# One fp32 product per head pair, in place of four fp16 products, in a gated cross-attention block

## The chip, the cores and the metric

The kernel runs on one core of a Trainium2 chip. The metric is the device time of one execution in microseconds. The profile is of one execution; its times are counted from the first instruction. PE is TensorE's matmuls, PEld its weight loads, DVE VectorE, ACT ScalarE, POOL GpSimd, SP the engine that issues most DMAs.

## The reference

The input is 128 sequences of 64 tokens with 128 channels, and a context of the same shape. Two blocks follow each other, each with a residual:

```python
x = x + tanh(g_xattn[0]) * xattn(layernorm(x), ctx)   # 16 heads of 8 channels, Tq = Tk = 64
x = x + tanh(g_ffn[0]) * ffn(layernorm(x))            # 128 -> 512 -> 128, relu
```

The attention projects q, k and v with biases, takes the softmax over the 64 keys of q·k/sqrt(8) for each head, multiplies with v and projects with Wo. In the second block a gate of 8 logits picks one of 8 experts for each token; the expert adds a low-rank term of rank 4 to the shared up-projection ahead of the relu. All inputs and outputs are fp32.

## The kernel before

**Tiling.** The 128 sequences are worked on in 16 groups of 8 sequences, which are four pairs (`NP` = 4) of two sequences; a pair fills the 128 partitions. The attention of a group is cut into eight units (`NU` = 8), u = 0 to 7: a unit is half of the heads of one pair, that is four head pairs. A unit has the following steps.

1. `guard_scores` (L1062) makes coarse scores with queries on the partitions, from the high halves alone, and `maxima` (L703) takes the maximum for each query. Once all eight units of a group have theirs, `guard_transpose` (L1069) turns the maxima of the group. This is the last thing that TensorE does for a group before it goes on with the next, and I use it as the beat of the loop.
2. `scores` (L1082, L1085) makes the scores with keys on the partitions, in two fp16 parts of k, and subtracts the guard by a product with a selection matrix. Two PSUM banks (`st_ps`) take turns.
3. `exps` (L508, L509) writes the exponentials of a unit twice, 128x512 each: `ph` in fp16 and `pf` in fp32. `low` (L761) on VectorE writes `pl` = `pf` - `ph` in fp16. Each has a ring of four buffers (`RING`).
4. `products` (L1101) multiplies with v. For each head pair the 128x128 exponentials are the weight, and V's 34 columns (two heads of 8 channels and a column of ones, for each of the two sequences) move through the array: four fp16 products, (ph, vh), (ph, vl), (pl, vh), (pl, vl), are summed in PSUM. The column of ones gives the sums of the softmax.
5. After each second unit `invert_sums` (L768) and `normalise` (L776) on VectorE take the result out of PSUM.

**V.** `project_v` (L1047) makes V of a group in fp32 products, `v_bias` (L743) adds the bias to give `vf` in fp32, `v_high` (L494) on ScalarE copies it to fp16 (`vh`), and `v_low` (L752) on VectorE makes the rest (`vl`). Both are block diagonal buffers, written in two halves of 64 partitions, with zeros and ones set once at the start (L924 to L929). `guard_scores` of unit 1 waits for `v_bias`, since V's PSUM bank is that of the guard scores.

**Order.** Each engine has its own program, written out by hand in a `body` for one group; semaphores join them. In the `body` for group i the engines also do the projections and guard scores of group i+1 (`ahead`), and the output projection, gate and feed-forward of group i-1 (`behind`). TensorE's order is at L1167 to L1234: turns of the old output, x and context (L1109, L1011, L1020), output projection (L1117), scores of units 0 and 1, projections of q and the first half of k (L1027), products 0 and 1, scores 2 and 3, the second half of k, V, turn of x2n (L1124), gate (L1132), up-projections (L1143) among scores and guard scores, products 2 and 3, scores 6 and 7, turn of the lora part (L1155), products 4 and 5, the rest of the up-projections, products 6 and 7 among guard scores, and the down projection (L1163). ScalarE's order is at L534 to L570 and VectorE's at L845 to L920. On VectorE q's parts (L710), `invert_sums` of units 0 and 1, q by head (L720) and k's low parts (L733) stand in this order; the first guard scores wait for the last of these, and the gate for the first half of L733. The transpose of the lora part waits for `lora_low` (L835), which stands behind `invert_sums` of units 2 and 3.

Bodies 0 and 1 stand by themselves, 2 to 13 run in a loop of three rounds of four, 14 stands by itself, and group 15 with all that remains is the tail (L1284 to L1329).

**fp32 matmuls.** The source has one call for each of them; the trace shows two instructions for each that is no transpose (the gate's 64 calls are 128 instructions of L1132).

Of the kernel before, what the change touches and what calls it, by code (L numbers as in the profile page):

```python
# [34 lines left out]
H, D = 16, 8  # L35
F, E, R = 512, 8, 4
P = 128
# [32 lines left out]
def build(nc, x, ctx_in, g_xattn, g_ffn, Wq, bq, Wkv, bkv, Wo, bo, gate_W, gate_b, wi_W, wi_b, wo_W, wo_b,  # L70
          lora_A, lora_B, row_masks, wo_rows, rank, out):
    with ExitStack() as ctx:
# [66 lines left out]
        vf = sb("vf", [P, NP, C])  # L139
        vh = sb("vh", [P, 2, NP, HP, 2, VW], F16)  # L140
        vl = sb("vl", [P, 2, NP, HP, 2, VW], F16)
        mx = sb("mx", [P, P], BF16)
        mT = sb("mT", [P, P], BF16)
        ph = sb("ph", [P, RING, 512], F16)
        pf = sb("pf", [P, RING, 512])
        pl = sb("pl", [P, RING, 512], F16)
# [74 lines left out]
        vf_ready = sem("vf_ready")  # L221
        vh_ready = sem("vh_ready")
        vl_ready = sem("vl_ready")
# [5 lines left out]
        ph_ready = sem("ph_ready")  # L229
        pf_ready = sem("pf_ready")  # L230
        pl_ready = sem("pl_ready")
# [202 lines left out]
        def _(act):  # L434
# [53 lines left out]
            def v_high(i, reused):  # L488
                act.wait_ge(vf_ready, i.n + 1)
                if reused:  # L490
                    act.wait_ge(pv_done, NU * (i.n - 1))
                for b in range(2):
                    rows = slice(64 * b, 64 * b + 64)
                    last = act.activation(vh[rows, i.parity, :, :, b, 0:2 * D],  # L494
                                          vf[rows, :, :].rearrange("r p (h d) -> r p h d", d=2 * D), ACT.Copy)
                last.then_inc(vh_ready, 1)

# [36 lines left out]
            def body(i, ahead, behind, ahead2, reused=True):  # L534
# [30 lines left out]
                if ahead:  # L565
                    v_high(i.next(), reused)
# [17 lines left out]
            act.wait_ge(buffers_set, 7)  # L584
# [3 lines left out]
            v_high(group(0), False)  # L588
# [54 lines left out]
        def _(dve):  # L643
# [102 lines left out]
            def v_low(i, reused):  # L746
                dve.wait_ge(vh_ready, i.n + 1)
                if reused:
                    dve.wait_ge(pv_done, NU * (i.n - 1))
                for b in range(2):  # L750
                    rows = slice(64 * b, 64 * b + 64)
                    last = dve.tensor_tensor(vl[rows, i.parity, :, :, b, 0:2 * D],  # L752
                                              vf[rows, :, :].rearrange("r p (h d) -> r p h d", d=2 * D),
                                              vh[rows, i.parity, :, :, b, 0:2 * D], ALU.subtract)
                last.then_inc(vl_ready, 1)

            def low(i, u, full):
                dve.wait_ge(pf_ready, NU * i.n + u + 1)
                if full or u >= RING:
                    dve.wait_ge(pv_done, NU * i.n + u + 1 - RING)  # L760
                dve.tensor_tensor(pl[:, u % RING, :], pf[:, u % RING, :], ph[:, u % RING, :], ALU.subtract) \  # L761
                    .then_inc(pl_ready, 1)
# [82 lines left out]
            def body(i, ahead, behind, ahead2, reused=True):  # L845
# [12 lines left out]
                low(i, 0, behind)  # L858
                low(i, 1, behind)
# [10 lines left out]
                if ahead:  # L870
                    v_bias(i.next())
                if behind:
                    best_logit(i.prev())
                low(i, 2, behind)
# [5 lines left out]
                low(i, 3, behind)  # L880
# [6 lines left out]
                low(i, 4, behind)  # L887
# [8 lines left out]
                low(i, 5, behind)  # L896
# [3 lines left out]
                low(i, 6, behind)  # L900
# [8 lines left out]
                low(i, 7, behind)  # L909
# [3 lines left out]
                if ahead:  # L913
                    v_low(i.next(), reused)
# [9 lines left out]
            for t in (kh, kl, vl, mx):  # L924
                dve.memset(t[:], 0.0).then_inc(buffers_set, 1)
            dve.memset(vh[:], 0.0).then_inc(buffers_set, 1)
            dve.wait_ge(buffers_set, 5)
            for b in range(2):
                dve.memset(vh[64 * b:64 * b + 64, :, :, :, b, 2 * D:VW], 1.0).then_inc(buffers_set, 1)  # L929
# [8 lines left out]
            v_bias(group(0))  # L938
            for u in range(NU):
                maxima(group(0), u)  # L940
            v_low(group(0), False)
# [16 lines left out]
            low(end, 0, True)  # L958
# [5 lines left out]
            low(end, 1, True)  # L964
            low(end, 2, True)
            invert_sums(end, 0)
            normalise(end, 0)
            low(end, 3, True)
            low(end, 4, True)
            invert_sums(end, 1)  # L970
            normalise(end, 1)
            low(end, 5, True)
            gate_logits(before)
            best_logit(before)
            low(end, 6, True)
# [9 lines left out]
            low(end, 7, True)  # L985
# [21 lines left out]
        def _(pe):  # L1007
# [43 lines left out]
            def guard_scores(i, u):  # L1051
# [4 lines left out]
                if u == 1:  # L1056
                    pe.wait_ge(vf_ready, i.n + 1)
# [31 lines left out]
            def products(i, u, full):  # L1089
                p = u // 2  # L1090
                if u == 0:
                    pe.wait_ge(vl_ready, i.n + 1)
                if u % 2 == 0 and (full or p >= 1):
                    pe.wait_ge(o_ready, NP * i.n + p)
                pe.wait_ge(pl_ready, NU * i.n + u + 1)
                for n in range(4):
                    hp = 4 * (u % 2) + n
                    to = o_ps[:, hp * 2 * VW:(hp + 1) * 2 * VW]
                    parts = [(a, v) for a in (ph, pl) for v in (vh, vl)]
                    for part, (a, v) in enumerate(parts):  # L1100
                        last = pe.matmul(to, a[:, u % RING, n * P:(n + 1) * P],  # L1101
# [260 lines left out]
```

## Time and profile before

| | |
|---|---|
| time of three runs | 576.19, 579.54, 581.37 us (median 579.54) |
| span of the profiled execution | 577.3 us (its own time is not listed) |
| TensorE, matmuls | 500.6 us busy (87%), 5666 instructions |
| TensorE, weight loads | 381.0 us (66%) |
| VectorE | 469.2 us (81%) |
| ScalarE | 386.0 us (67%) |
| GpSimd | 94.2 us (16%) |
| mean granted clock of TensorE | 0.950 |
| chain that ended last | PE 50%, DVE 19%, ACT 14%, issue 12% |

### The profile page before, as it was taken

What the parts mean: (1) busy time and instruction counts of PE and PEld (TensorE: products, weight loads), DVE (VectorE), ACT (ScalarE), POOL (GpSimd) and SP (SyncE); (2) the same over time, 40 slices, a digit from 0 to 9 for tenths busy, and PEclk for the clock granted to TensorE, in tenths of its full rate; (3) what the DMA queues carried; (4) which work ended last, traced back from release to release, by engine and by line L of the source; (5) the groups of instructions that cost most, each with busy time, mean ns of one, the idle gap of its engine ahead of it and who ended that gap; (6) DMA issues with size and microseconds to landing.
All of it is one profiled execution on the core that took longest, in us unless ns stands there. A gap on an engine that the chain in (4) does not pass through costs nothing.

```text
span 577.3 us, 15324 instructions
## 1 busy us (share of the span) xinstructions
PE 500.6 (87%) x5666; PEld 381.0 (66%) x5666; DVE 469.2 (81%) x1258; ACT 386.0 (67%) x779; POOL 94.2 (16%) x111
## 2 busy tenths in 40 slices
PE   3577789898998987999898989789898998989976
PEld 2455567676776765668676767567676776767653
DVE  6869698998889887698989889498998988798721
ACT  3666476868667675766768686376868766675722
POOL 7110110202020210202002020020202020110110
PEclk9798789999899989889998999789999998999989
DMA  7110000102010100101010010100101000000000
GB/s 155 30 57 1 19 20 28 31 2 57 2 48 9 39 19 23 40 2 37 22 37 19 3 55 3 41 20 21 37 2 56 3 20 2 20 1 20 2 18 19
DMA packets 34068, 15.03 MB, mean 26 GB/s; under 512 B 7956, under 2 KB 33856, under 8 KB 33984
## 3 DMA queue, kind: packets, MB, share of 16 engines
q1 hardware_dynamic: 31728, 13.61, 8.8%
q8 instruction: 49, 0.80, 0.6%
q10 hardware_dynamic: 2256, 0.33, 0.4%
q14 instruction: 35, 0.29, 0.2%
HBM read 9.74 MB, written 4.19 MB: 24 GB/s over the span
## 4 chain that ended last, share of the span: by engine, by line
PE 50%; DVE 19%; ACT 14%; issue 12%; POOL 3%; DMA 1%; ACTq 0%; DVEq 0%; POOLq 0%; SPq 0%
PE bank_e L1163 9%; ACT kh L482 7%; PE bank_d L1117 6%; PE o_ps L1101 5%; PE bank_d L1143 4%; PE st_ps L1082 4%; DVE kl L733 4%; ACT x2n L441 3%; PE bank_b L1062 3%; PE bank_c L1143 2%; POOL rstd L369 2%; PE bank_c L1132 2%; PE bank_a L1062 2%; DVE st L647 2%; PE st_ps L1085 2%
## 5 line engine op out<-in xcount | busy, mean ns | idle before, releaser
L508 ACT ACTIVATE ph<-st_ps 128x512 f16<-128x512 f32 x128 | 76.7, 600 | 74.6 <-PE st_ps L1085 74.6
L369 POOL TENSOR_TENSOR rstd<-var,half_power 128x4 f32<-128x4 f32 x32 | 38.2, 1193 | 444.9 <-DVE var L664 444.9
L761 DVE TENSOR_TENSOR pl<-pf,ph 128x512 f16<-128x512 f32 x128 | 86.7, 687 | 2.3 <-ACT pf L509 1.9
L509 ACT ACTIVATE pf<-st_ps 128x512 f32<-128x512 f32 x128 | 77.3, 604 | 0.0
L1082 PE MATMUL st_ps<-qm,kh 128*128 128x256 f16 x256 | 74.2, 290 | 0.3
L1085 PE MATMUL st_ps<-mT,pick 128*128 128x128 bf16 x512 | 74.0, 228 | 0.0
L1082 PE MATMUL st_ps<-qm,kl 128*128 128x256 f16 x256 | 73.9, 289 | 0.0
L1101 PE MATMUL o_ps<-vh,ph 128*128 128x34 f16 x512 | 58.4, 179 | 4.2 <-DVE pl L761 3.3
L1163 PE MATMUL bank_e<-wot,hid 128*128 128x128 f32 x512 | 60.7, 277 | 0.8 <-ACT hid L531 0.8
L1101 PEld LDWEIGHTS o_ps<-vh,ph 128*128 128x128 f16 x512 | 49.2, 96 | 16.8 <-issue 10.8
L1163 PEld LDWEIGHTS bank_e<-wot,hid 128*128 128x128 f32 x512 | 58.4, 192 | 1.9 <-ACT hid L531 1.5
L1085 PEld LDWEIGHTS st_ps<-mT,pick 128*128 128x128 bf16 x512 | 52.9, 103 | 8.9
L1101 PE MATMUL o_ps<-vl,ph 128*128 128x34 f16 x512 | 57.8, 177 | 0.0
L1101 PE MATMUL o_ps<-vh,pl 128*128 128x34 f16 x512 | 57.8, 177 | 0.0
L1101 PE MATMUL o_ps<-vl,pl 128*128 128x34 f16 x512 | 57.7, 177 | 0.0
L1101 PEld LDWEIGHTS o_ps<-vl,ph 128*128 128x128 f16 x512 | 49.3, 96 | 5.0 <-issue 5.0
L1101 PEld LDWEIGHTS o_ps<-vl,pl 128*128 128x128 f16 x512 | 49.0, 96 | 0.0
L1101 PEld LDWEIGHTS o_ps<-vh,pl 128*128 128x128 f16 x512 | 49.0, 96 | 0.0
L703 DVE TENSOR_REDUCE mx<-bank_a 128x8 bf16<-128x512 f32 x64 | 44.1, 689 | 2.8 <-PE bank_a L1062 1.3
L703 DVE TENSOR_REDUCE mx<-bank_b 128x8 bf16<-128x512 f32 x64 | 43.2, 675 | 1.5 <-PE bank_b L1062 0.6
L787 DVE TENSOR_TENSOR x<-bank_d,xb 128x512 f32<-128x512 f32 x16 | 11.1, 692 | 40.2 <-PE bank_d L1117 40.1
L1132 PE MATMUL bank_c<-gatew,x2nT 128*128 128x40 f32 x128 | 18.1, 293 | 28.1 <-ACT x2nT L520 28.0
(134 smaller groups left out, 1227.4 us busy)
## 6 DMA issues: line engine op xcount, KB each, us to landing
xt<-in_x SPq DMA_DIRECT2D x16, 256.0 KB, 2.9
ct<-in_ctx SPq DMA_DIRECT2D x16, 256.0 KB, 3.7
out<-ot SPq DMA_DIRECT2D x16, 256.0 KB, 2.5
wirows<-in_L_ffn_wi_W SPq DMA_DIRECT2D x1, 256.0 KB
worows<-in_L_ffn_wo_W SPq DMA_DIRECT2D x1, 256.0 KB
wq<-in_L_xattn_Wq ACTq DMA_DIRECT2D x2, 64.0 KB
wk<-in_L_xattn_Wkv ACTq DMA_DIRECT2D x2, 64.0 KB
perm<-in_wo_rows SPq DMA_DIRECT2D x1, 128.0 KB
```

The lines of the kernel that those rows point to most:

```text
L369: pool.tensor_tensor(to[:, :], var[:, :], half_power[:, :], ALU.pow).then_inc(done, 1)
L482: last = act.activation(kh[rows, i.parity, :, g, b, :], k_ps[half][rows, n * 256:(n + 1) * 256].rearrange("r (p s) -> r p s", p=NP), ACT.I ...
L508: act.activation(ph[:, u % RING, :], st_ps[u % 2][:, :], ACT.Exp, scale=SCALE).then_inc(ph_ready, 1)
L509: act.activation(pf[:, u % RING, :], st_ps[u % 2][:, :], ACT.Exp, scale=SCALE).then_inc(pf_ready, 1)
L703: dve.tensor_reduce(mx[:, 8 * u:8 * u + 8], s_ps[u % 2][:, :].rearrange("q (n k) -> q n k", k=S), AX_X, ALU.max, negate=True).then_inc(s_m ...
L761: dve.tensor_tensor(pl[:, u % RING, :], pf[:, u % RING, :], ph[:, u % RING, :], ALU.subtract) \
L1082: pe.matmul(to, k[:, i.parity, p, g, :, :].rearrange("r b k -> r (b k)"), q, start=(part == 0), stop=False, skip_group_check=True)
L1085: last = pe.matmul(to[:, jj * P:(jj + 1) * P], pick[:, p * HP + 2 * g + jj, :], mT[:, :], start=False, stop=True, skip_group_check=True)
L1101: last = pe.matmul(to, a[:, u % RING, n * P:(n + 1) * P], v[:, i.parity, p, hp, :, :].rearrange("k b w -> k (b w)"), start=(part == 0), st ...
L1117: last = pe.matmul(bank_d[64 * h:64 * h + 64, m * 2 * C:(m + 1) * 2 * C], oT[:, 2 * m + h, j, :], wohs[:, j].rearrange("r b c -> r (b c)") ...
L1143: pe.matmul(up_ps[f][:, :], wit[:, f * P:(f + 1) * P], x2nT[:, :], start=True, stop=False, skip_group_check=True)
L1163: last = pe.matmul(bank_e[:, p * P:(p + 1) * P], hid[:, f, p * P:(p + 1) * P], wot[:, f, :], start=(f == 0), stop=(f == NF - 1))
```

## The change

The exponentials are written once, in fp32, and V is kept in fp32 in one block diagonal buffer `vb`. `products` then issues one fp32 product for each head pair, in place of four fp16 ones. `low`, `v_high` and `v_low` are gone with their buffers and semaphores and with every call; `v_bias` writes `vb` itself, in two halves of 64 partitions, and takes over the wait for the products that last read that half of the buffer. `exps` waits for `pv_done` alone, `products` for `pf_ready` and, at unit 0, for `vb_ready`. At the start one buffer is set to zero in place of two. Everything else keeps its place.

```diff
@@ exps
-                    act.wait_ge(pl_ready, NU * i.n + u + 1 - RING)
-                act.activation(ph[:, u % RING, :], st_ps[u % 2][:, :], ACT.Exp, scale=SCALE).then_inc(ph_ready, 1)
                 act.activation(pf[:, u % RING, :], st_ps[u % 2][:, :], ACT.Exp, scale=SCALE).then_inc(pf_ready, 1)
@@ v_bias
-            def v_bias(i):
+            def v_bias(i, reused):
                 dve.wait_ge(v_done, i.n + 1)
-                dve.wait_ge(vl_ready, i.n)
-                dve.tensor_tensor(vf[:, :, :], bank_b[:, :].rearrange("k (p c) -> k p c", p=NP),
-                                  bvt[:, None, :].broadcast_to([P, NP, C]), ALU.add).then_inc(vf_ready, 1)
...
                 if reused:
                     dve.wait_ge(pv_done, NU * (i.n - 1))
                 for b in range(2):
                     rows = slice(64 * b, 64 * b + 64)
+                    last = dve.tensor_tensor(vb[rows, i.parity, :, :, b, 0:2 * D],
+                                             bank_b[rows, :].rearrange("k (p h d) -> k p h d", p=NP, d=2 * D),
+                                             bvt[rows, :].rearrange("k (h d) -> k h d", d=2 * D)[:, None]
+                                             .broadcast_to([64, NP, HP, 2 * D]), ALU.add)
+                last.then_inc(vb_ready, 1)
...
@@ guard_scores
                 if u == 1:
-                    pe.wait_ge(vf_ready, i.n + 1)
+                    pe.wait_ge(vb_ready, i.n + 1)
@@ products
-                    pe.wait_ge(vl_ready, i.n + 1)
+                    pe.wait_ge(vb_ready, i.n + 1)
...
-                pe.wait_ge(pl_ready, NU * i.n + u + 1)
+                pe.wait_ge(pf_ready, NU * i.n + u + 1)
                 for n in range(4):
                     hp = 4 * (u % 2) + n
                     to = o_ps[:, hp * 2 * VW:(hp + 1) * 2 * VW]
-                    parts = [(a, v) for a in (ph, pl) for v in (vh, vl)]
-                    for part, (a, v) in enumerate(parts):
-                        last = pe.matmul(to, a[:, u % RING, n * P:(n + 1) * P],
-                                         v[:, i.parity, p, hp, :, :].rearrange("k b w -> k (b w)"),
-                                         start=(part == 0), stop=(part == 3))
+                    last = pe.matmul(to, pf[:, u % RING, n * P:(n + 1) * P],
+                                     vb[:, i.parity, p, hp, :, :].rearrange("k b w -> k (b w)"),
+                                     start=True, stop=True)
                 last.then_inc(pv_done, 1)
```

## Rows read from the trace of the kernel before

**Rows 1.** Cores (span, mean granted clock), and the page's busy time.

```profile
core 0: 577.3 us, clock 0.950
...
PE 500.6 (87%) x5666; PEld 381.0 (66%) x5666; DVE 469.2 (81%) x1258; ACT 386.0 (67%) x779; POOL 94.2 (16%) x111
```

**Rows 2.** Groups by line, whole run: busy us, mean ns | idle before, releaser.

```profile
L761 DVE TENSOR_TENSOR pl<-pf,ph 128x512 f16<-128x512 f32 x128 | 86.7, 687 | 2.3 <-ACT pf L509 1.9
...
L508 ACT ACTIVATE ph<-st_ps 128x512 f16<-128x512 f32 x128 | 76.7, 600 | 74.6 <-PE st_ps L1085 74.6
...
L752 DVE TENSOR_TENSOR vl<-vf,vh 64x512 f16<-64x512 f32 x32 | 21.9, 686 | 3.6 <-ACT vh L494 3.3
L494 ACT ACTIVATE vh<-vf 64x512 f16<-64x512 f32 x32 | 20.9, 652 | 2.9 <-DVE vf L743 2.6
```

**Rows 3.** Source line L1069: ns min/median/max, first and last start us.

```profile
L1069 PE MATMUL bank_b<-identb,mx x16: 229/229/286, 32.7 to 528.7; 128*128 128x128 bf16 x16
```

**Rows 4.** Windows of one group: us, busy (instructions) by engine, clock, DMA.

```profile
core 0: us, PE busy (x) PEld busy (x) DVE busy (x) ACT busy (x) POOL busy (x), PEclk, DMA share, GB/s
400.93:415.36 14.43, 12.45 (x138) 9.20 (x138) 12.12 (x38) 11.81 (x26) 4.06 (x4) 1.00 0.20 56
415.36:417.21 1.85, 1.85 (x10) 1.28 (x11) 1.79 (x5) 1.83 (x4) 0.00 (x0) 1.00 0.03 9
417.21:432.54 15.33, 14.97 (x208) 12.06 (x206) 14.63 (x37) 10.10 (x19) 1.22 (x2) 1.00 0.01 2
```

**Rows 5.** Timeline (start us, us, ..., idle before), stretch A: ACT, DVE, PE.

```profile
406.80 0.62 ACT L509 ACTIVATE pf<-st_ps 128x512 f32<-128x512 f32 x1
407.28 1.04 ACT L470 ACTIVATE qlow<-bank_a,bqlow,masks 128x256 f16<-128x256 f32 x2
...
412.70 1.91 ACT L482 ACTIVATE kh<-bank_a,biasc 64x256 f16<-64x256 f32 x4
...
410.06 0.25 DVE L768 RECIPROCAL linv<-o_ps 128x16 f32<-128x16 f32 x1
...
414.71 1.98 DVE L733 SCALAR_TENSOR_TENSOR kl<-bank_a,biasc,kh 64x256 f16<-64x256 f32 x4 [0.17 <-ACT kh L482]
...
415.36 1.08 PE L1132 MATMUL bank_c<-gatew,x2nT 128*128 128x40 f32 x8 [1.98 <-ACT x2nT L520]
```

**Rows 6.** Timeline of PE: gate and products, V's projection, gate at half clock.

```profile
540.08 1.08 PE L1132 MATMUL bank_c<-gatew,x2nT 128*128 128x40 f32 x8
540.99 0.19 PE L1101 MATMUL o_ps<-vh,ph 128*128 128x34 f16 x1
...
541.80 0.27 PE L1082 MATMUL st_ps<-qm,kh 128*128 128x256 f16 x1
...
411.76 1.16 PE L1047 MATMUL bank_b<-wv,cT 128*128 128x128 f32 x8
412.75 0.62 PE L1124 MATMUL bank_d<-ident,x2n 128*128 128x128 f32 x4
...
559.96 1.93 PE L1132 MATMUL bank_c<-gatew,x2nT 128*128 128x40 f32 x8 [0.69 <-ACT x2nT L520]
561.69 2.05 PE L1143 MATMUL bank_d<-x2nT,wit 128*128 128x512 f32 x2
```

**Rows 7.** Timeline of stretch B: DVE, then PE.

```profile
416.82 0.68 DVE L743 TENSOR_TENSOR vf<-bank_b,bvt 128x512 f32<-128x512 f32 x1
...
422.01 0.39 PE L1062 MATMUL bank_a<-kh,qm 128*128 128x128 f16 x4
422.69 0.40 PE L1155 MATMUL bank_c<-ident,la 128*128 128x128 f16 x4 [0.29 <-DVE la L835]
...
427.52 0.38 PE L1062 MATMUL bank_a<-kh,qm 128*128 128x128 f16 x4
...
428.53 0.40 PE L1062 MATMUL bank_b<-kh,qm 128*128 128x128 f16 x4
```

**Rows 8.** Timeline, end of body 0; groups by line, the start's memset.

```profile
62.89 0.29 PE L1069 MATMUL bank_b<-identb,mx 128*128 128x128 bf16 x1 [3.23 <-DVE mx L703]
...
L926 DVE MEMSET vh<- 128x2176 f16 x1 | 1.9, 1872 | 0.4 <-issue 0.4
```

More of the change, by code:

```diff
@@ L220, in build @@
         v_done = sem("v_done")
-        vf_ready = sem("vf_ready")
-        vh_ready = sem("vh_ready")
-        vl_ready = sem("vl_ready")
+        vb_ready = sem("vb_ready")
         s_done = sem("s_done")
@@ L486, in k_high @@
                 last.then_inc(kh_ready, 1)
[L488 to L496, printed above, removed]
             def copy_mT(i):
@@ L564, in body @@
                     relu(i.prev(), 3)
-                if ahead:
-                    v_high(i.next(), reused)
                 if ahead2:
@@ L583, in _ @@
                 q_high(group(0), half)
-            act.wait_ge(buffers_set, 7)
+            act.wait_ge(buffers_set, 6)
             for half in range(2):
@@ L587, in _ @@
             ln1_apply(group(1))
-            v_high(group(0), False)
             act.wait_ge(late_loaded, ALL_LATE)
@@ L751, in v_low @@
                     rows = slice(64 * b, 64 * b + 64)
[L752 to L762, printed above, removed]
+                    last = dve.tensor_tensor(vb[rows, i.parity, :, :, b, 0:2 * D],
[3 more added lines that the diff above has]
+                last.then_inc(vb_ready, 1)
             heads_ps = o_ps[:, 0:HP * 2 * VW].rearrange("q (n w) -> q n w", w=VW)
@@ L857, in body @@
                     ln2_variance(i.prev())
-                low(i, 0, behind)
-                low(i, 1, behind)
                 if ahead:
@@ L870, in body @@
                 if ahead:
-                    v_bias(i.next())
+                    v_bias(i.next(), reused)
                 if behind:
                     best_logit(i.prev())
-                low(i, 2, behind)
                 if behind:
@@ L879, in body @@
                     by_rank(i.prev())
-                low(i, 3, behind)
                 if behind:
@@ L886, in body @@
                     one_hot(i.prev())
-                low(i, 4, behind)
                 if behind:
@@ L895, in body @@
                     lora_low(i.prev())
-                low(i, 5, behind)
                 if ahead:
@@ L899, in body @@
                     maxima(i.next(), 2)
-                low(i, 6, behind)
                 invert_sums(i, 2)
@@ L908, in body @@
                     maxima(i.next(), 4)
-                low(i, 7, behind)
                 if ahead:
@@ L913, in body @@
                 if ahead:
-                    v_low(i.next(), reused)
                     maxima(i.next(), 6)
@@ L922, in _ @@
             ln1_all(group(0))
-            for t in (kh, kl, vl, mx):
+            for t in (kh, kl, vb, mx):
                 dve.memset(t[:], 0.0).then_inc(buffers_set, 1)
-            dve.memset(vh[:], 0.0).then_inc(buffers_set, 1)
-            dve.wait_ge(buffers_set, 5)
+            dve.wait_ge(buffers_set, 4)
             for b in range(2):
-                dve.memset(vh[64 * b:64 * b + 64, :, :, :, b, 2 * D:VW], 1.0).then_inc(buffers_set, 1)
+                dve.memset(vb[64 * b:64 * b + 64, :, :, :, b, 2 * D:VW], 1.0).then_inc(buffers_set, 1)
             ln1_all(group(1))
@@ L937, in _ @@
                 k_low(group(0), half, False)
-            v_bias(group(0))
+            v_bias(group(0), False)
             for u in range(NU):
                 maxima(group(0), u)
-            v_low(group(0), False)
             dve.wait_ge(tanh_ready, 2)
@@ L957, in _ @@
             before, end = group(NG - 2), group(NG - 1)
-            low(end, 0, True)
             residual(before)
@@ L963, in _ @@
             ln2_variance(before)
-            low(end, 1, True)
-            low(end, 2, True)
             invert_sums(end, 0)
             normalise(end, 0)
-            low(end, 3, True)
-            low(end, 4, True)
             invert_sums(end, 1)
             normalise(end, 1)
-            low(end, 5, True)
             gate_logits(before)
             best_logit(before)
-            low(end, 6, True)
             is_best(before)
@@ L984, in _ @@
             lora_low(before)
-            low(end, 7, True)
             invert_sums(end, 3)
```

10 lines of the change are left out of this document (1 added, 9 removed).

## The prediction

> **What bounds the kernel now.** I read the page first: 577.3 us, TensorE busy 87% of it, its granted clock 0.950 on the mean [rows 1]. That share counts each matmul until its result has landed, so it does not yet say that TensorE is the limit. The costliest groups come next: the sixteen-bit copy of the exponentials, their low half on VectorE, and the halving of V take 77, 87 and 43 us, none of it needed after the change [rows 2]. That is an engine's time, not the path's. So I looked for the beat: the last transpose of a group (L1069) comes 16 times, 32.7 to 528.7, a mean period of 33.1 us [rows 3]. One group at full clock throughout, from 400.93 to 432.54, is 31.61 us long and falls into three stretches [rows 4]. In A (14.43 us) ScalarE and VectorE are busy for over four fifths, and TensorE ends with a stop of 1.98 us for the transposed x2n [rows 5]. Then come the gate and an up-projection (1.85). In B (15.33) TensorE is busy for 14.97 while ScalarE has a third of the time free [rows 4]. So B is TensorE's, and six of the eight units of products lie in it; units 0 and 1 lie in A.
>
> **What a product costs.** One stretch late in the run shows both prices side by side at full clock [rows 6]. The gate's four fp32 products are eight instructions, two for each product: every fp32 matmul here that is no transpose counts so. They take from 540.08 to 540.99, 114 ns each. The two units of fp16 products behind them are 32 instructions, from 540.99 to 541.80, 25 ns each. The gate's product has an fp32 weight of 128x128 and 40 moving columns; the new product has the same weight and 34 columns. So a unit (four head pairs) goes from 16 x 25 ns = 0.405 us to 8 x 114 ns = 0.91 us: **+0.51 us**, although the instructions are halved. Bounds: were it the columns that set it, 34/40 of 114 is 97 ns, a unit of 0.78 (+0.37); V's projection, again a full fp32 weight, takes 0.99 us for eight, 124 ns, a unit of 0.99 (+0.59) [rows 6]. I take 114, from the row that is nearest in shape. By the Trainium skill (FP8 and Floating Point Precision, TensorE Precision Notes) true fp32 is four passes through the array; four passes of 34 columns are just the four fp16 products over again, and the sum would have +0 here. The gate's rows speak against that: twice 114 ns for 40 columns is no four times 25.
>
> **Stretch A, the cover.** The two removed exponentials of units 0 and 1 are 0.48 us of ScalarE each (the last of the four starts at 406.80, what follows at 407.28 [rows 5]), but q's low part, which starts there, can't come before its projection is done (0.4 earlier), and its second half waits for the second projection. ScalarE thus gains about 0.4 us up to k's high part. On TensorE the products of units 0 and 1 now take 1.82 for 0.81, and behind them in its order stand the scores of units 2 and 3, k's second half and V's projection, all 1.0 us later; k's second high part starts when k is there, at about 412.9 in place of 412.70 [rows 5], and the transposed x2n and so the gate are 0.2 late. TensorE's stop shrinks from 1.98 to about 1.2: that is what covers the rest of the 1.0. VectorE loses two lows (0.69 us each [rows 2]), but then waits for unit 1's products to invert the sums: 410.5 in place of 410.06; q by head and both low parts of k, which start at 414.71, follow 0.4 late [rows 5] and reach the first guard scores just as TensorE does. A: **+0.2**, between -0.4 (all covered, the ScalarE gain kept) and +1.0 (nothing covered).
>
> **Stretch B.** Six units by 0.51: +3.04. V's bias (L743, 0.68 us at 416.82 [rows 7]) becomes two instructions of 64 rows. The low halves of V over 64 rows cost 686 ns each [rows 2], as much as L743 over 128, so the bias takes twice as long, and the second guard scores, which wait for it, lose 0.3 of the 0.7 (unit 4's scores run beside the rest). Its new wait, for the products of the group before the present one, is over long before. The sixteen-bit splitting of V (L494, L752 [rows 2]) was off the path and leaves nothing there. The six lows go from VectorE (0.69 each), and with them TensorE's small stops: 0.45 us at the transposed lora part (four guard scores at 422.01 occupy 0.23, the transpose stands at 422.69), and 0.38 around unit 7 (guard scores of 0.22 at 427.52 and a unit of 0.41, yet the next stand at 428.53) [rows 7]. The lora part now waits for unit 3's products instead, because the inversion of their sums stands ahead of it on VectorE; that gives back about 0.1. Sum of B: 3.04 + 0.3 + 0.1 - 0.83 = **+2.6**. What is late next is TensorE itself, in every part of B.
>
> **Sum.** A period becomes 31.61 + 2.8 = 34.4. Fourteen bodies (1 to 14) have this form: 14 x 2.8 = +39. In body 0, with no former group beside it, VectorE sets the end: the last transpose waits 3.23 us for a maximum [rows 8]. Eight lows and the low half of V less the second bias instruction (some 6 us by the durations there [rows 2]) come off VectorE's order; TensorE then follows at its new pace, 8 x 0.51 longer where it has no slack, so I take -3.5, nearer to the wait in that row than to nothing (0 to -4.5). The start loses one memset of 1.9 us (L926) [rows 8] ahead of q's parts, partly hidden by k's high part on ScalarE: -1. The tail has the eight units of the last group on TensorE, +4.1 if bare, 0 if its stops for lows and exponentials cover all; those are some 2 us by my estimate from the stops of 0.4 us each [rows 7]: +2. ScalarE's freed 0.48 us per unit in B and all of the shorter instruction lists count nothing: TensorE hides them. Total 39 - 3.5 - 1 + 2 = +36.5. The span becomes 614; the median of the three times, 579.54, lies 2.2 above the span of the profiled execution, whose own time isn't listed, and I put the same around the new one: **616 us**, 6% slower. Unit price of 97 to 124 ns: -13 to +7 us (92 units); A: -8 to +11. Taken together as independent, 601 to 630.
>
> **Rivals.** (1) *TensorE doesn't slow*: the fp32 product streams as fast as four fp16 ones, or is emitted as one instruction. The four passes of the Trainium skill's page on precision (section above) would have it so. Then only the relief is left: A -0.4, B -0.83 + 0.4, so 14 x -0.8 = -12, body 0 -4.5, start -1, tail -1: **561 us**, faster by 3%. It decides where a unit costs under about 0.55 us, 68 ns an instruction. For it: VectorE sheds 87 + 22 us less the second bias instruction, ScalarE 77 + 21 [rows 2]. Against it: the gate's rows, and no fp32 instruction with a full weight in these rows comes below 114. Chance 0.07; just at the balance, within 1%, another 0.03. (2) *The clock falls under the new products.* At half clock the gate's eight instructions take 1.73 us (559.96 to 561.69) in place of 0.91 [rows 6], so two units would take 3.5 in place of 1.82. Were one pair of units in each of the 14 groups caught so, that is +1.6 x 14 = +23: **639 us**. For it: the new stream writes fewer columns in the same time than the old. Against it: TensorE's long stop in A, in which it now stands still for 1.98 us of each group, becomes shorter, and the clock is 0.950 with that stop. Chance 0.10. (3) *VectorE becomes the bound in A*, by the later inversion that it now waits for: q by head, k's low parts, the gate's logits and V's bias all stand behind it, and the guard scores wait for them. At the full +1.0 of the two units the period is 35.2, **628 us**; it is inside the forecast's range.
>
> **Numbers.** Forecast (with the third case) 0.80, first rival 0.07, balance 0.03, second 0.10. The range from 601 to 639 takes in the forecast's own and the second rival. The three times of the kernel before are 0.9% apart, so 1% is what can be told from no change: faster 0.07, same 0.03, slower 0.90.
>
> **What would show it.** Right: 1024 product instructions at 110 to 120 ns from start to start, TensorE's stop ahead of the gate near 1.2 us, no stop at the lora transposes, a period of 34.4 at full clock, VectorE and ScalarE less busy by some 98 us each, and the chain of waits almost all TensorE in B. Wrong: products at 25 to 60 ns apart (first rival); a granted clock under 0.90 (second); guard scores of a group standing for k's low part for over half a microsecond (third). What would upset the whole is a product price that the gate's rows don't carry.

## The result, and the profile after

The changed kernel takes 600.15 us (median of four runs, 594.72 to 604.11) against 579.74 for the kernel before on the same chip: ratio **1.033 [1.028, 1.039]**. The change makes the kernel slower, as forecast, but by 20 us where I had 36, and 600.15 lies just under the range of 601 to 639. The longest run, 604.11, counts as slow and is not in the ratio. The profiled execution is the fastest of the four (594.72, span 592.8), so the two traces differ by 15.5 us, less than the medians (its executions near the median have spans of 598.3 us at a mean clock of 0.969, against 0.977 in the profiled one); the account below is of the traces.

First the page of the changed kernel: span, busy time by engine, granted clock in 40 slices, and the shares of the chain that ended last.

```profile
span 592.8 us, 12769 instructions
...
PE 538.4 (91%) x4642; PEld 429.6 (72%) x4642; DVE 376.5 (64%) x1113; ACT 307.0 (52%) x619; POOL 88.2 (15%) x111
...
PEclk9798799999999999999899999999999999999899
...
PE 83%; ACT 6%; DVE 6%; issue 3%; DMA 1%; ACTq 0%; POOL 0%; DVEq 0%; SPq 0%; POOLq 0%
```

Against [rows 1], VectorE is 93 us less busy and ScalarE 79, and TensorE is now 83% of the chain where it was 50%. The clock line is to be held against that of the kernel before, which has thirteen slices below 9 to this one's five. The clock line of the kernel before is the first row below; the second row is its bodies 1 to 14 (from the last transpose of group 1 to that of group 15), as a window with the columns of [rows 4].

```profile
PEclk9798789999899989889998999789999998999989
...
62.89:528.72 465.83, 427.64 (x4943) 327.62 (x4943) 400.08 (x1082) 331.41 (x668) 72.51 (x82) 0.96 0.08 23
```

The windows of the changed kernel: the group at full clock that answers to [rows 4] cut at the same places (A, gate and first up-projection, B), and its bodies 1 to 14.

```profile
406.71:421.30 14.59, 13.35 (x123) 10.09 (x121) 10.09 (x36) 11.08 (x24) 3.65 (x4) 1.00 0.20 56
421.30:423.15 1.85, 1.85 (x10) 1.28 (x11) 1.79 (x5) 0.85 (x2) 0.00 (x0) 1.00 0.00 0
423.15:440.51 17.36, 17.35 (x160) 14.85 (x159) 11.01 (x30) 6.94 (x13) 1.22 (x2) 1.00 0.00 1
...
59.73:541.90 482.17, 460.28 (x4046) 369.90 (x4047) 319.58 (x955) 262.60 (x528) 66.98 (x82) 0.99 0.08 22
```

A grew by 0.16 us, the gate's stretch by nothing, B by 2.03. In B TensorE's busy time now leaves 0.01 us of 17.36 free, though two short waits of 0.17 and 0.12 us lie inside it, as busy time runs until a result has landed: TensorE is the limit there. The clock is 0.99 in place of 0.96, which is the part that I had not counted.

The timeline of TensorE in the changed kernel (start, length, instructions merged, idle time before in brackets) and two rows of its waits (total, times, longest):

```profile
59.73 0.29 PE L1015 MATMUL bank_b<-identb,mx 128*128 128x128 bf16 x1 [1.89 <-DVE mx L680]
...
234.15 0.65 PE L1053 MATMUL bank_c<-ident,on 128*128 128x128 f32 x4 [2.16 <-issue]
...
421.30 1.08 PE L1076 MATMUL bank_c<-gatew,x2nT 128*128 128x40 f32 x8 [1.25 <-ACT x2nT L500]
...
426.02 1.87 PE L1045 MATMUL o_ps<-vb,pf 128*128 128x34 f32 x16
427.72 0.28 PE L1028 MATMUL st_ps<-qm,kh 128*128 128x256 f16 x1
...
429.39 0.40 PE L1099 MATMUL bank_c<-ident,la 128*128 128x128 f16 x4
```

```profile
PE bank_c L1076 <- ACT x2nT L500: 18.4, 15, 1.5
...
PE bank_c L1053 <- issue: 3.9, 2, 2.2
```

Two units of products start at 426.02, and what follows them starts at 427.72: 16 instructions in 1.70 us (1.76 for units 4 and 5, 0.86 each for units 6 and 7, and 1.80 for units 0 and 1 in A). The gate waits 1.25 us; in [rows 5] it was 1.98. The two stops with the releaser "issue" stand at the first transpose of a loop round, where the loop has just jumped back: TensorE waits for nothing that the trace shows. They are 2.16 and 1.76 us; in the kernel before the same two were 3.51 and 3.79.

**The account of the two traces**, in us:

| | predicted | measured |
|---|---|---|
| start, to the first "last transpose" [rows 3] | -1 | -1.3 |
| body 0 | -3.5 | -1.9 (30.20 to 28.33) |
| period at full clock, x 14 | +39 (31.61 to 34.4) | +30.7 (31.61 to 33.80) |
| stops at the two jumps | not in the sum | -3.4 (7.30 to 3.92) |
| TensorE's time at half clock in bodies 1 to 14 | not in the sum | about -10.8 (37.9 us of it to 9.4) |
| tail | +2 | +2.4 |
| sum | +36.5 | +15.7; the spans say +15.5 |

The time at half clock is twice the length of a body times what its granted clock lacks to 1.00, added body by body: 7 of the 14 bodies lie below 1.00 before the change, 2 after it. Its price, 0.38 us for each us of it, is from the fourth experiment; the third gives 0.47 in the changed kernel, and with that for the 9.4 us the row is -10.

### The profile page after: what moved, and what is told of

The parts are those of the page before. It is cut to its first block, busy times and chain, and to the rows that moved or that the text cites. A ratio compares the mean times of both kernels' runs of the same rounds, so it can differ in the third digit from the quotient of the medians.

```text
span 592.8 us, 12769 instructions
## 1 busy us (share of the span) xinstructions
PE 538.4 (91%) x4642; PEld 429.6 (72%) x4642; DVE 376.5 (64%) x1113; ACT 307.0 (52%) x619; POOL 88.2 (15%) x111
## 4 chain that ended last, share of the span: by engine, by line
PE 83%; ACT 6%; DVE 6%; issue 3%; DMA 1%; ACTq 0%; POOL 0%; DVEq 0%; SPq 0%; POOLq 0%
PE o_ps L1045 19%; PE st_ps L1028 10%; PE bank_e L1107 9%; PE bank_d L1061 5%; PE bank_a L973 5%; PE bank_d L1087 5%; PE st_ps L1031 5%; ACT kh L474 4%; PE bank_b L1008 3%; PE bank_e L1087 3%; PE bank_c L1076 3%; PE bank_a L1008 2%; PE bank_c L1087 2%; PE bank_c L973 2%; PE bank_b L973 2%
## 5 line engine op out<-in xcount | busy, mean ns | idle before, releaser
L1045 PEld LDWEIGHTS o_ps<-vb,pf 128*128 128x128 f32 x1024 | 121.9, 192 | 14.3 <-issue 13.2
L1045 PE MATMUL o_ps<-vb,pf 128*128 128x34 f32 x1024 | 125.6, 275 | 0.6 <-DVE on L741 0.6
L733 DVE RECIPROCAL linv<-o_ps 128x16 f32<-128x16 f32 x64 | 16.5, 257 | 72.2 <-PE o_ps L1045 72.2
L710 DVE SCALAR_TENSOR_TENSOR kl<-bank_a,biasc,kh 64x256 f16<-64x256 f32 x64 | 30.9, 483 | 11.4 <-ACT kh L474 10.7
L741 DVE TENSOR_TENSOR on<-o_ps,linv 64x128 f32<-64x128 f32 x128 | 36.5, 285 | 1.6
L511 ACT ACTIVATE hid<-bank_d,biasc 128x512 f32<-128x512 f32 x32 | 22.0, 687 | 29.0 <-PE bank_d L1093 29.0
L1087 PE MATMUL bank_d<-x2nT,wit 128*128 128x512 f32 x64 | 36.7, 657 | 0.0
L474 ACT ACTIVATE kh<-bank_a,biasc 64x256 f16<-64x256 f32 x64 | 30.0, 468 | 12.0 <-PE bank_a L973 11.3
L1008 PEld LDWEIGHTS bank_a<-kh,qm 128*128 128x128 f16 x256 | 19.5, 105 | 22.7 <-issue 16.1
L807 DVE TENSOR_TENSOR ot<-bank_e,x1b 128x512 f32<-128x512 f32 x16 | 11.1, 691 | 36.7 <-PE bank_e L1107 36.7
```

The source lines that it names most:

```text
L474: last = act.activation(kh[rows, i.parity, :, g, b, :], k_ps[half][rows, n * 256:(n + 1) * 256].rearrange("r (p s) -> r p s", p=NP), ACT.I ...
L741: last = dve.tensor_tensor(on[rows, p].rearrange("q b n d -> q n b d"), heads_ps[rows, :, j * D:(j + 1) * D].rearrange("q (n b) d -> q n b ...
L1008: last = pe.matmul(bank[:, n * P:(n + 1) * P], qm[:, i.parity, p, g, 2 * jj:2 * jj + 2, :].rearrange("r j q -> r (j q)"), kh[:, i.parity, ...
L1045: last = pe.matmul(to, pf[:, u % RING, n * P:(n + 1) * P], vb[:, i.parity, p, hp, :, :].rearrange("k b w -> k (b w)"), start=True, stop=True)
L1087: pe.matmul(up_ps[f][:, :], wit[:, f * P:(f + 1) * P], x2nT[:, :], start=True, stop=False, skip_group_check=True)
```

## The experiments

My theory after the traces: the product's price is real and nearly as forecast, and the sum went wrong outside the full-clock body, because less work on the side shortens TensorE's stop in A, and the clock then falls less often. The rival: the clock has nothing to do with the stop (the fp32 stream itself, or chance, keeps it up), and the product was simply priced too high.

**1. The relief alone.** The changed kernel with `pf` and `vb` in fp16, and the same product four times, so that the old kernel's stream of fp16 products stands in the new kernel's order.

```diff
-        vb = sb("vb", [P, 2, NP, HP, 2, VW])
+        vb = sb("vb", [P, 2, NP, HP, 2, VW], F16)
...
-        pf = sb("pf", [P, RING, 512])
+        pf = sb("pf", [P, RING, 512], F16)
...
-                                     start=True, stop=True)
+                    for part in range(4):
...
+                                         start=(part == 0), stop=(part == 3))
```

> All of the relief of the change, at the old price on TensorE: exponentials written once, but in fp16, V kept once in fp16, no lows, and four equal fp16 products per head pair (the low parts are left out; the factor of four cancels in the softmax). My theory, that the slowdown is the price of the fp32 product alone and the relief is small because TensorE is the limit in two thirds of a group: a unit 0.41 us, a period at full clock of 30.6 to 31.2 us (before 31.61, changed kernel 33.80), time 550 to 568 us, ratio 0.95 to 0.98. Rival, that the two engines' relief is worth what they shed (98 us each): under 530 us. Rival, that the relief is nothing: 575 to 582 us.

Measured: 543.8 us, ratio 0.936 [0.932, 0.941], below the range of my theory. Its windows, cut as above:

```profile
405.65:419.64 13.99, 12.35 (x140) 9.11 (x137) 10.93 (x36) 11.09 (x24) 3.66 (x4) 1.00 0.21 58
...
421.49:436.09 14.60, 14.59 (x207) 12.06 (x206) 10.98 (x30) 6.94 (x13) 1.22 (x2) 1.00 0.01 2
...
58.77:496.97 438.20, 410.57 (x4943) 318.63 (x4943) 330.07 (x955) 262.64 (x528) 67.05 (x82) 0.98 0.09 24
```

So the change is two things of opposite sign: the relief of ScalarE and VectorE gives 36 us, and the fp32 product takes 56 (543.8 to 600.15). Of the relief, the period gives 1.17 us (A 0.44, B 0.73), 16 in 14 bodies; the jump stops 2.9 (2.26 and 2.19 are left); the clock some 8 (half-clock time 15.4 in place of 37.9, the gate's stop 1.64); body 0 gives 4.4 (30.19 to 25.84) and the tail 2.3. In place of the fp16 products the fp32 ones add 2.76 to B, which is 6 x 0.46, and 0.60 to A, where the shrinking stop (1.64 to 1.25) covers the rest of 0.99 (units 0 and 1, 1.80 for 0.81).

**2. Columns or weight?** The changed kernel with 17 of the 34 moving columns (the second sequence's half of each product is left out).

```diff
-                    to = o_ps[:, hp * 2 * VW:(hp + 1) * 2 * VW]
+                    to = o_ps[:, hp * 2 * VW:hp * 2 * VW + VW]
...
-                                     vb[:, i.parity, p, hp, :, :].rearrange("k b w -> k (b w)"),
+                                     vb[:, i.parity, p, hp, 0, :],
```

> The changed kernel with 17 of the 34 moving columns of each product (the second sequence's block is left out; o_ps is set to one at the start). If the fp32 weight sets a product's price, a unit stays at 0.85 to 0.90 us and the time within 1% of the changed kernel, ratio 1.025 to 1.04. If the columns and their passes set it, a unit falls to about 0.45 us, the period by some 2.5 us and the time to 560 to 570 us, ratio 0.97 to 0.985.

Measured: 601.19 us, ratio 1.034 [1.024, 1.044], as the changed kernel. One unit and what follows it in the timeline:

```profile
437.58 1.02 PE L1046 MATMUL o_ps<-vb,pf 128*128 128x17 f32 x8
...
438.44 0.38 PE L1009 MATMUL bank_a<-kh,qm 128*128 128x128 f16 x4
```

Eight instructions in 0.86 us, as with 34 columns: 108 ns each. Half of the columns is worth nothing, so the columns do not set the price here. With an fp16 weight of the same size and fp16 columns it was 25 ns [rows 6]. I take the fp32 weight for what sets it; that it is the weight and not fp32 as such is argued, since no run mixes the two types. The Trainium skill (TensorE: Matmul & The Clock Gate, Weight-path perf modes — Fast Weight Load (FWL) and DoubleRow) says that the fast weight load is on for 128 weights of an input type that is not FP32; these two rows agree with it.

**3. A longer stop.** The changed kernel with an idle copy on ScalarE ahead of the copy of x2n that the gate waits for.

```diff
+                act.activation(idle_out[:, :], idle_in[:, :], ACT.Copy)
                 act.activation(x2nT[:, :], bank_d[:, :], ACT.Copy).then_inc(x2nT_copied, 1)
```

> The changed kernel with one idle activation of 128x768 on ScalarE ahead of the copy of x2n's transpose, so that TensorE's stop before the gate grows from 1.25 us to 1.9 to 2.0 us, as before the change. Theory that the clock falls after stops of this length: the half-clock stretches in bodies 1 to 14 come back, from 1 to between 4 and 8; each costs about 1.3 us; period at full clock 34.5, time 614 to 622 us, ratio 1.055 to 1.075. Rival, that the denser fp32 stream keeps the clock up whatever the stop: still 0 to 2 stretches, time 608 to 612 us, ratio 1.045 to 1.055.

Measured: 626.74 us, ratio 1.077 [1.069, 1.085], above the range of my theory. The trace is of the longest execution (630.33, mean clock 0.938); the other three lie at 0.937 to 0.952, the changed kernel's four at 0.963 to 0.977. Gate in the timeline, and bodies 1 to 14:

```profile
414.41 1.56 PE L1080 MATMUL bank_c<-gatew,x2nT 128*128 128x40 f32 x8 [2.10 <-ACT x2nT L503]
...
62.63:574.47 511.84, 478.46 (x4046) 384.08 (x4047) 319.75 (x955) 274.38 (x542) 66.95 (x82) 0.95 0.07 20
```

With the fp32 stream unchanged and the stop at 2.10 us the clock is 0.95 again, and 8 of 14 bodies are below 1.00 (52 us at half clock): the fp32 stream does not keep the clock up by itself. The period at full clock is 34.46, 0.66 longer, which is 9 of the 29.7 us by which bodies 1 to 14 grew. The rest, some 20, goes with the 43 us more at half clock, 0.47 for each.

**4 and 5. The stop filled.** 24 idle products into a free bank ahead of the gate in the kernel before, 12 in the changed one. The edit in `gate`, of the kernel before:

```diff
             def gate(i, k_before):
+                if k_before:
+                    pe.wait_ge(out_ready, i.n)
+                    for _ in range(24):
+                        pe.matmul(bank_e[:, 0:P], identb[:, :], pick[:, 0, :], start=True, stop=True)
```

> The kernel before with 24 idle bf16 matmuls (128x128 weight, 128 columns, into a bank that nobody reads then) on TensorE ahead of the gate's wait in bodies 1 to 14: 1.3 us of activity inside the stop of 1.98 us, of which some 0.7 is left, and not one instruction less of work anywhere. Theory, that the half-clock stretches follow the stop before the gate: the stretches at the gates (6 in the profile before) fall to 0 to 2, time 568 to 573 us, ratio 0.98 to 0.99; the stops at the jump stay. Rival, that the stretches come with the mix of work and not with the stop: as many stretches, time 578 to 583 us.

> The changed kernel with 12 such idle matmuls (0.65 us inside its stop of 1.25 us). A control: there is one half-clock stretch in 14 bodies to gain, so 594 to 601 us, ratio 1.025 to 1.037. If the filler itself costs (it delays the gate), 605 us and more.

Measured: the kernel before falls to 570.11 us, ratio 0.984 [0.979, 0.989]; the changed one is at 594.22, 1.028 [1.022, 1.034]. The kernel before with idle products: its clock line, the idle products and the gate, and bodies 1 to 14:

```profile
PEclk9877799999999999899999999899999999999998
...
407.00 1.50 PE L1131 MATMUL bank_e<-pick,identb 128*128 128x128 bf16 x24
...
409.15 1.08 PE L1136 MATMUL bank_c<-gatew,x2nT 128*128 128x40 f32 x8 [0.64 <-ACT x2nT L520]
...
64.91:521.26 456.35, 434.32 (x5278) 338.29 (x5279) 398.49 (x1082) 330.92 (x668) 72.48 (x82) 0.99 0.08 23
```

With experiment 3, where TensorE's own work was unchanged, this decides it. 335 more matmuls, and bodies 1 to 14 are 9.5 us shorter, at a period of 31.6 where the clock is full, just that of the kernel before; the stop changed, from 1.98 to 0.64. Nor is it chance: the four executions have mean clocks of 0.969 to 0.976, the seven of the kernel before beside them 0.946 to 0.957. The clock record of the kernel before fits: in bodies 1 to 14 it falls to half clock nine times, seven of them 1.4 to 2.1 us behind the end of the gate's stop and two at the jump stops. The three bodies that remain below 1.00 are the first and the two with a jump stop. It also gives the price: 9.5 us, and the 0.6 by which the jump stops happen to be longer here (3.82 and 4.09), for 26.4 us less at half clock, 0.38 for each. In the changed kernel the same filling moves nothing inside the trace (482.11 in place of 482.17 for bodies 1 to 14): its stop of 1.25 was short enough, and the intervals of the two ratios overlap. With the clock held up in both, the change costs 594.2 - 570.1 = 24 us.

**6. One fp16 product.** Experiment 1 with one product for each head pair in place of four (the low parts of both factors are left out).

```diff
-                    for part in range(4):
+                    for part in range(1):
...
-                                         start=(part == 0), stop=(part == 3))
+                                         start=(part == 0), stop=(part == 0))
```

> Exponentials written once in fp16, V kept once in fp16, one fp16 product per head pair (low parts left out): the relief and a product at a quarter of the old price. Against the run with four equal fp16 products (543.8 us) a unit falls from 0.41 to 0.10 us. If TensorE is the limit in B, the period at full clock falls by 1.5 to 1.9 us from 30.44, time 512 to 524 us, ratio 0.885 to 0.905. Rival, that VectorE's chain of maxima and normalisations takes over: a period above 29.5, time 530 to 540 us, ratio 0.915 to 0.935. Stops at the jump: if they go with the length of TensorE's loop, under 1.5 us (some 1900 instructions a round); if with something else, 2 us as in the other runs.

Measured: 553.93 us, 0.955 [0.951, 0.960]: 10 us slower than with four products, as no theory had it. The gate, and bodies 1 to 14:

```profile
326.97 1.18 PE L1077 MATMUL bank_c<-gatew,x2nT 128*128 128x40 f32 x8 [1.97 <-ACT x2nT L500]
...
55.70:504.45 448.75, 404.31 (x3599) 300.03 (x3600) 327.77 (x955) 262.60 (x528) 67.03 (x82) 0.93 0.08 23
```

With shorter products TensorE comes earlier to the gate and stands 1.97 us; 13 of 14 bodies are below 1.00, 57.5 us at half clock. Here the removal of work on TensorE itself was paid back by the clock.

**7, 8 and 9. The jump.** TensorE's loop with two groups a round in place of four: in the changed kernel, in the kernel before, and (on all four engines that loop) in the kernel of experiment 6.

```diff
-            with pe.Fori(0, NG // 4 - 1) as k:
-                i = Group(4 * k + 2, 0, 2 * k + 1)
-                for _ in range(4):
+            with pe.Fori(0, NG // 2 - 2) as k:
+                i = Group(2 * k + 2, 0, k + 1)
+                for _ in range(2):
```

> The changed kernel with TensorE's loop as six rounds of two groups in place of three rounds of four: five jumps back in place of two, half as long a loop. If the stop at a jump is the same for each jump (1.8 to 2.2 us of issue), the time rises by three such stops, 6 to 9 us, ratio 1.043 to 1.052. If the stop goes with the length of the loop's code (2940 matmuls and loads a round before the change, 2424 after it), five stops of about 1 us or less: the time changes by less than 2 us, ratio 1.03 to 1.04.

> The kernel before with TensorE's loop as six rounds of two groups in place of three rounds of four, nothing else. In the changed kernel the same edit took away the stops at the jump (no fetch of TensorE's code at all in the loop) and 4 to 6 us. Theory, that the stops and what they do to the clock were a cost of the old kernel that the change cut without being meant to: the two groups of 38.2 and 39.4 us fall to 31.6 to 33, time 564 to 570 us, ratio 0.972 to 0.984. Rival, that the old kernel's stop at the jump comes from another engine's code (VectorE stands 2.6 us there too): stops of 2 to 4 us at five jumps, time 585 to 600 us, ratio 1.01 to 1.035.

> One fp16 product per head pair as in the run beside it, and the loops of TensorE, ScalarE, VectorE and GpSimd as rounds of two groups. If the stops at the jump cost what they did in the changed kernel, 4 to 8 us less than the run beside it: 506 to 518 us, ratio 0.875 to 0.895. If other engines' jumps (five in place of two) take the gain back: the same within 2 us.

Measured: 594.87 us (1.023 [1.016, 1.029]), 576.07 (0.994 [0.992, 0.996]) and 551.78 (0.950 [0.946, 0.955]). Of the kernel before with two groups a round: TensorE's waits on "issue", two more waits that are read below, and the instruction fetches on the queue q8 (packets, MB, share); the kernel before has 7.3 us in two such waits and 49 packets, the changed one with two groups a round no such wait and 14 packets:

```profile
PE bank_c L1109 <- issue: 1.3, 5, 0.3
...
PE bank_d L1117 <- ACT oT L514: 4.6, 3, 2.2
...
ACT oT L514 <- issue: 5.3, 2, 2.9
...
q8 instruction: 17, 0.28, 0.2%
```

The stop at the jump is the fetch of TensorE's code: in the changed kernel with two groups a round the queue fetches nothing once the first round is over (from 167 us until the loop is left), and no stop is left; in the kernel before at most 0.3 us. By the Trainium skill (Runtime: NRT & Kernel Launch, Instruction fetch mechanics) TensorE's instruction memory holds 2048 instructions, and a taken branch whose target is not in the current window has to wait for a fetch. The rows agree: four bodies of the kernel before are 4 x 2 x 353 = 2824 matmuls and weight loads (my expectation had 2940), of the changed one 2312 (2424), of the kernel of experiment 6 2056; two bodies of the first two kernels are 1412 and 1156. The size of the stop stays open: experiment 1 has as many instructions as the kernel before, and stops of 2.2 us in place of 3.7.

As for the price, I expected 10 us or more in the kernel before, by way of the clock. It gave 3.4. Of the 7.3 us at the two old jumps a good half came back under another name: the output projection (L1117) now waits 2.2 and 1.7 us there for ScalarE's copy of the turned output, and ScalarE, whose loop still has rounds of four, stands 5.3 us in two stops on "issue". So the rival of the expectation, another engine's jump, held in part. And the gate still waits 1.98 us, and 7 of 14 bodies stay below 1.00. In the third kernel all 14 do, and 2 us are gained. The clock follows the stop in A.

**10. VectorE's part of the relief.** The kernel before without the eight `low` calls; the products take `ph` twice (the low part of the exponentials is left out, the number of products is not).

```diff
-                low(i, 0, behind)
-                low(i, 1, behind)
...
-                    parts = [(a, v) for a in (ph, pl) for v in (vh, vl)]
+                    parts = [(a, v) for a in (ph, ph) for v in (vh, vl)]
```

> The kernel before without the lows of the exponentials (VectorE's 128 instructions), the fp16 exponentials standing in for them in the products (the low part is left out), both exponentials still written by ScalarE and V still split: VectorE's relief alone. All of the relief together gave a period at full clock of 30.44 in place of 31.61. If VectorE's part is TensorE's stops in B, 0.8 us: period 30.7 to 30.9, time 560 to 568 us, ratio 0.965 to 0.98. Rival, that ScalarE's second exponential is what counts (A's length): period 31.3 to 31.6, time 574 to 582 us.

Measured: 571.45 us, 0.985 [0.980, 0.989], between the two theories. The period is 31.20, so the lows are 0.41 of the 1.17 us of experiment 1; the jump stops (3.88, 3.68) stay about where they were, and the half-clock time goes from 37.9 to 32.0. The rest of the relief, its effect on stop and clock included, needs ScalarE's second exponential or V's splitting gone as well; these two were not tried apart.

**11. Three products of four.** The kernel before without (pl, vl), with two groups a round and the idle products, so that neither jump nor clock blurs it.

```diff
-                    parts = [(a, v) for a in (ph, pl) for v in (vh, vl)]
+                    parts = [(ph, vh), (ph, vl), (pl, vh)]
...
-                                         start=(part == 0), stop=(part == 3))
+                                         start=(part == 0), stop=(part == 2))
```

> The kernel before with its exponentials and V split as they were, three of the four fp16 products (low times low left out), loops of two groups on TensorE, ScalarE, VectorE and GpSimd, and the 24 idle matmuls ahead of the gate: what the study found, with the precision of the old split all but kept. From the run with the filler (570.1 us): the two groups with a jump of 37.3 and 37.6 us fall to the common period (-11), and six units in B by 0.1 us each (-0.6 in a period, -8 in 14): 549 to 558 us, ratio 0.947 to 0.963. Rival, that VectorE with its lows sets the period: 557 to 562 us.

Measured: 561.5 us, 0.967 [0.963, 0.971]. One period of it, and its waits at the lora part:

```profile
385.46:417.07 31.61, 30.18 (x347) 23.20 (x346) 28.51 (x78) 23.73 (x48) 5.29 (x6) 1.00 0.09 25
...
PE bank_c L1159 <- DVE la L835: 8.0, 15, 0.6
```

A quarter of the products gone, and the period is 31.61 as before: TensorE only waits longer for VectorE (8.0 us at the lora part; 4.6 in experiment 4). The 8.6 us gained against experiment 4 are that kernel's two long bodies with a jump stop (37.31 and 37.60 us; 32.13 and 32.11 here). So in the kernel before VectorE limits B as much as TensorE does.

**12. All together.** Experiment 6 with two groups a round and the 24 idle products.

> One fp16 product per head pair, loops of two groups, and 24 idle matmuls ahead of the gate. Without the filler this kernel takes 551.8 us at a clock of 0.92, and its stop of 1.98 us is followed by a half-clock stretch in every group. Theory: with the stop at 0.7 us the stretches go, the period at full clock falls from 31.27 to between 28.8 and 29.9, time 515 to 532 us, ratio 0.89 to 0.92, below the run with four equal products (543.8). Rival, that VectorE's chain sets the period of 31.3: 545 to 552 us.

Measured: **529.91 us, 0.915 [0.910, 0.919]**, the fastest here. Its clock line, the gate, and bodies 1 to 14; then, of the same kernel without the idle products (experiment 9), bodies 1 to 14:

```profile
PEclk9898899999999999999999999999999999999779
...
342.12 1.08 PE L1081 MATMUL bank_c<-gatew,x2nT 128*128 128x40 f32 x8 [0.64 <-ACT x2nT L500]
...
56.25:478.42 422.17, 397.11 (x3935) 302.65 (x3935) 325.32 (x955) 262.88 (x528) 67.03 (x82) 1.00 0.08 23
```

```profile
56.20:503.88 447.68, 406.96 (x3598) 302.13 (x3599) 327.63 (x955) 262.92 (x528) 67.13 (x82) 0.92 0.08 22
```

The two differ by the idle products alone: 337 more matmuls, a clock of 1.00 for 0.92, and 25.5 us less. This kernel rounds the exponentials and V to fp16 and leaves their low parts out; its time shows what the order can reach with short products, not a replacement. Of the kernels that leave nothing out, the kernel before with idle products (570.11) is the fastest here.

## Why the prediction was wrong

**The step that failed is the sum**, in its sentence "Fourteen bodies (1 to 14) have this form". They did not: half of them ran below full clock and two held a jump stop, and both shrank with the change. Times at full clock for one body, times fourteen, kept 37.9 us at half clock and 7.3 us of stops as if they were constants: 14 of the 21 us by which the trace misses the sum. I had the cause in hand: "TensorE's stop shrinks from 1.98 to about 1.2" came out (1.25), and I used it only as an argument against the second rival, not as a gain. Experiments 3, 4 and 12 show that this stop moves the clock. At the price of experiment 4 the sum would have been 36.5 - 10.8 = 26 with it. That "all of the shorter instruction lists count nothing" left no room for the jump stops, which gave 3.4 us; whether the shorter lists did it is not shown, as experiment 1, with TensorE's list as long as before, had 2.9 of them.

**The terms that were mis-sized** are in the period, 2.19 us in place of 2.8 (8.5 us in 14 bodies). A product instruction takes 108 ns, not 114: the gate's eight, taken as the nearest row, were a run of one length only, and 0.86 lies within my bounds of 0.78 to 0.99 for a unit. The six units of B thus add 2.73, not 3.04. The second guard scores wait 0.17, not 0.3, and the down projection is 0.14 shorter, which I had not seen coming. The lora transposes lose 0.12 as forecast (0.1), and the stops of 0.83 are gone. In sum 2.73 + 0.17 + 0.12 - 0.83 - 0.14 = 2.05; measured 2.03. Body 0 gave 1.9 of 3.5: VectorE's maximum still ends it, with a wait of 1.89 us in place of 3.23.

**What held:** A at +0.16 (+0.2), the stop in A, the start, the tail, and the sign. The lower bound of 97 ns, by columns, is the wrong mechanism: experiment 2 shows that 17 and 34 columns take the same time. VectorE lost 93 us of busy time (98 forecast). ScalarE lost 79: the two exponentials of a unit overlapped by some 0.1 us each (0.62 long, the next 0.48 later [rows 5]), and busy time counts an overlap once.

**The rivals.** The first, TensorE not slowed, did not come: a unit takes 0.86 us, not the 0.41 of four fp16 products. Experiment 1 built its case: 543.8 us where I had 561, again for lack of the clock and the jumps, by 1.17 us of the period where I had 0.8, and by the tail (2.3 for 1). The second, the clock falling under the new products, went the other way: the clock rose from 0.950 to 0.977. The third, VectorE as the bound in A, did not come: A's guard scores were not late. "So B is TensorE's" was half of the truth of the kernel before; [rows 4] has VectorE busy for 14.63 of 15.33 us, and experiment 11 shows that it held B too. This did not hurt the forecast, since the change takes VectorE's load away.

**What stays open:** why the jump stop is 3.5 to 4.1 us in the kernel before and in experiments 4 and 10, and 1.7 to 2.3 in all with the new order, and why the same stop in A drops the clock in some bodies and not in others (7 of 14 in the kernel before, all 14 in experiment 9, at 1.98 us each).

## What to carry to other kernels

Do not multiply the period of one full-clock body by the number of bodies: list the bodies below full clock and the stops at loop jumps, and ask of a change whether it shortens or lengthens TensorE's regular stop, since that alone was worth 9 us (kernel before) and 22 us (one fp16 product). With 17 or 34 moving columns a product's time did not go by its columns, so replacing four fp16 products by one fp32 product was decided here by 4 x 25 against 2 x 108 ns. Where an edit relieves one engine and loads another, measure the two halves apart: here they were -36 and +56 us.

## What the runs showed of the hardware

- A product with a 128x128 fp32 weight takes 108 ns an instruction with 17 and with 34 moving columns, and is two instructions; an fp16 one takes 25 ns and is one.
- A stop of 1.25 us or less, once in 30 to 34 us, left the clock full in 10 to 13 of 14 bodies; one of 1.95 to 2.10 us dropped it in 6 to 14 of 14. A us at half clock cost 0.38 us in the kernel before and 0.47 in experiment 3; the gate's eight instructions by themselves lose 0.47 (1.73 for 0.91 us in [rows 6]).
- Idle matmuls in such a stop made the kernel before 1.6% faster and the kernel of experiment 9 4%; they cost nothing in the period.
- Removing three quarters of the fp16 products (experiment 1 to 6) made the kernel 10 us slower.
- TensorE's loop of four groups stops 1.7 to 4.1 us at each jump to fetch code, one of two groups 0.3 at most; with TensorE's stop gone, ScalarE's own stop at its jump (up to 2.9 us) shows.
